# First-layer attention: values for all queries at once in every second slot, instead of half of the queries in every slot

**Trace summary.** One profiled execution on the slowest core, in us unless ns is written; L12 is line 12 of the kernel. 1 busy time (PEld: TensorE's weight loads), 2 busy tenths in 40 slices (PEclk: granted clock), 3 DMA queues, 4 the chain that ended last, 5 costly groups with the idle time before them and its releaser, 6 DMA issues.

```text
span 1187.8 us, 20011 instructions
## 1 busy us (share of the span) xinstructions
PE 1122.9 (95%) x7168; PEld 578.0 (49%) x7168; DVE 839.2 (71%) x1818; ACT 785.1 (66%) x1778; POOL 105.2 (9%) x171
## 2 busy tenths in 40 slices
PE   4799999999998999999999999989999999999897
PEld 1334443445454354554544564435455556555454
DVE  4888989856754487666576877766757767887763
ACT  3177777687665676677577757775766786676661
POOL 6110111112121010000000000000000000000000
PEclk9999999899989999999999999999999999999999
DMA  3312231303310000000000000000000000000000
GB/s 100 97 47 47 67 73 43 86 17 88 80 35 3 1 2 1 1 1 1 1 2 1 1 1 1 1 1 9 2 1 1 1 1 1 1 1 2 1 9 18
DMA packets 17481, 25.10 MB, mean 21 GB/s; under 512 B 5352, under 2 KB 9448, under 8 KB 17000
## 3 DMA queue, kind: packets, MB, share of 16 engines
q1 hardware_dynamic: 15912, 22.00, 7.2%
q0 software_dynamic: 1472, 1.82, 0.5%
HBM read 7.72 MB, written 1.05 MB: 7 GB/s over the span
## 4 chain that ended last, share of the span: by engine, by line
PE 83%; DVE 7%; ACT 6%; issue 2%; POOL 1%; DMA 1%; SPq 0%; ACTq 0%; DVEq 0%; POOLq 0%
PE ps_a L1012 14%; PE ps_o L1056 10%; PE ps_g L791 9%; PE ps_o L988 8%; PE ps_b L1026 6%; PE ps_a L967 4%; PE ps_o L1060 4%; PE ps_b L944 4%; PE ps_g L801 3%; PE ps_g L824 3%; PE ps_g L901 3%; PE ps_b L1035 2%; PE ps_g L923 2%; PE ps_a L944 2%; DVE neg L1417 2%
## 5 line engine op out<-in xcount | busy, mean ns | idle before, releaser
L1428 DVE TENSOR_REDUCE neg_max<-ps_a 128x2 f32<-128x1024 f32 (+1 forms) x192 | 207.2, 1079 | 103.5 <-PE ps_a L1012 103.3
L1132 ACT ACTIVATE p_t<-ps_a 128x512 f32<-128x512 f32 (+1 forms) x384 | 207.8, 593 | 95.4 <-PE ps_a L967 93.0
L1177 ACT ACTIVATE p_t<-ps_b 128x512 f32<-128x512 f32 x320 | 177.8, 602 | 84.3 <-PE ps_b L1026 39.1
L1012 PE MATMUL ps_a<-k,q 64*128 64x512 f32 (+1 forms) x1024 | 196.6, 480 | 2.4 <-ACT p L1156 2.4
L1156 ACT ACTIVATE p<-ps_a,neg_max 128x512 f32<-128x512 f32 x256 | 175.3, 703 | 2.7 <-DVE neg_max L1428 2.3
L1026 PE MATMUL ps_b<-ident_r,p_r 128*128 128x128 f32 x1024 | 129.5, 270 | 0.1
L1026 PEld LDWEIGHTS ps_b<-ident_r,p_r 128*128 128x128 f32 x1024 | 98.5, 141 | 60.4 <-issue 56.4
L791 PE MATMUL ps_g<-h_t,w 128*128 128x512 f32 x214 | 123.1, 658 | 4.3 <-DVE q_parts L1371 2.8
L1012 PEld LDWEIGHTS ps_a<-k,q 64*128 64x128 f32 x1024 | 75.6, 186 | 100.8 <-issue 85.2
L1056 PE MATMUL ps_o<-p_t,v 128*64 128x512 f32 x512 | 124.0, 605 | 0.0
L1439 DVE TENSOR_SCALAR p<-p,r_sum 128x512 f32<-128x512 f32 x256 | 117.4, 501 | 4.5
(11 more groups left out here) (158 smaller groups left out, 1488.4 us busy)
## 6 DMA issues: line engine op xcount, KB each, us to landing
q<-q_parts SPq DMA_DIRECT2D x128, 64.0 KB, 2.1
k<-k_parts SPq DMA_DIRECT2D x64, 64.0 KB, 2.0
w<-wimg_dram SPq DMA_DIRECT2D x2, 1024.0 KB, 5.3
k<-k_parts SPq DMA_DIRECT2D x64, 19.2 KB, 1.8
w<-wimg_dram SPq DMA_DIRECT2D x1, 1088.0 KB, 5.6
xs<-x_dram POOLq DMA_DIRECT2D x4, 256.0 KB, 4.5
out_dram<-xs SPq DMA_DIRECT2D x4, 256.0 KB, 2.2
w<-wimg_dram SPq DMA_DIRECT2D x1, 960.0 KB, 5.2
```

What stands on the lines that cost most here:

```text
L1012: last = pe.matmul(ps_a[:, 2 * (n % 2) + e, nk * pp:nk * pp + nk], q1[64 * e:64 * e + 64, par, pp, 128 * i:128 * i + 128], k1[64 * e:64 * ...
L1132: act.activation(p_t[0:kn, m % NPT, 2 * pp + e, :], ps_a[0:kn, bank_exp(r, n), :], ACT.Exp).then_inc(exp0_done[e], 1)
L1177: act.activation(p_t[:, 2 * par + half, :, cols], ps_b[:, half, :].rearrange("k (n q) -> k n q", n=4), ACT.Copy).then_inc(pt_copied, 1)
L1428: dve.tensor_reduce(neg_max[:, n % NR, :, 0:np_], ps_a[:, banks, 0:np_ * nk].rearrange("q e (p k) -> q e p k", p=np_), AX.X, ALU.max, nega ...
```

**Old kernel.**

| | before |
|---|---|
| median of 3 runs | 1190.58 us (1189.2 to 1192.35) |
| the profiled execution | 1189.66 us |
| its span | 1187.8 us |
| TensorE busy | 1122.9 us, 95% of the span |
| VectorE busy | 839.2 us, 71% |
| ScalarE busy | 785.1 us, 66% |
| granted TensorE clock, mean | 0.989 |
| values of the first layer, self attention | from 60.6 to 264.5 us |
| values of the first layer, cross attention | from 265.9 to 407 us |

**Computes.**

```python
def _mha(q_in, kv_in, wq, bq, wk, bk, wv, bv, wo, bo):     # first layer, HEADS = 16, HD = 8
    q = (q_in @ wq.T + bq).reshape(b, -1, HEADS, HD).transpose(0, 2, 1, 3)
    k = (kv_in @ wk.T + bk).reshape(b, -1, HEADS, HD).transpose(0, 2, 1, 3)
    v = (kv_in @ wv.T + bv).reshape(b, -1, HEADS, HD).transpose(0, 2, 1, 3)
    scores = jnp.einsum('bhqd,bhkd->bhqk', q, k) * HD ** (-0.5)
    p = jax.nn.softmax(scores, axis=-1)
    o = jnp.einsum('bhqk,bhkd->bhqd', p, v)
    o = o.transpose(0, 2, 1, 3).reshape(b, -1, WIDTH)
    return o @ wo.T + bo

h = _layernorm(x, ln1_g, ln1_b)
x = x + _mha(h, h, sa_wq, sa_bq, sa_wk, sa_bk, sa_wv, sa_bv, sa_wo, sa_bo)
h = _layernorm(x, ln2_g, ln2_b)
x = x + _mha(h, context, ca_wq, ca_bq, ca_wk, ca_bk, ca_wv, ca_bv, ca_wo, ca_bo)
```

**Patch.** All 512 queries of a slice are multiplied in the slot that had the first half; the slot after it has none. The semaphore of the values counts slices instead of halves. In the timetable, a job of self attention (and a layer norm) from slot 28 on, other than the small transpose "mt", is put only in slots with an odd number.

```diff
         def place(at, job, step=2, odd=0):
             x = 2 * at + odd
-            while x in jobs0:
+
+            while x in jobs0 or (step == 2 and odd == 0 and at >= 28 and job[0] != "mt" and x // 2 % 2 == 0):
                 x += step
...
     for r in range(FIRST_1):
-        for half in range(2):
-            i = g - T0[r] - 3 - half
-            if 0 <= i < steps0(r) and i % 2 == 0:
-                g4, rest = divmod(i, group_steps(r))
-                found.append((r, g4, rest // 2, half))
+        i = g - T0[r] - 3
+        if 0 <= i < steps0(r) and i % 2 == 0:
+            g4, rest = divmod(i, group_steps(r))
+            found.append((r, g4, rest // 2))
...
-            def values0(r, g4, kt, half):
+            def values0(r, g4, kt):
...
-                cols = slice(256 * half, 256 * half + 256)
                 for j in range(4):
                     col = 27 * (4 * h2 + j) + 9 * gi
-                    last = pe.matmul(ps_o[32 * j:32 * j + 32, cols], v0[a][:, q % 2, kt, col:col + 32],
-                                     p_t[:, n % NPT, j, cols], start=gi == 0 and kt == 0 and half == 0,
+                    last = pe.matmul(ps_o[32 * j:32 * j + 32, :], v0[a][:, q % 2, kt, col:col + 32],
+                                     p_t[:, n % NPT, j, :], start=gi == 0 and kt == 0,
                                      stop=gi == 1 and kt == key_tiles(r) - 1, skip_group_check=True)
                 last.then_inc(values0_done, 1)
...
-                    act.wait_ge(values0_done, 2 * (m - NPT + 1))
+                    act.wait_ge(values0_done, m - NPT + 1)
```

More of the change, by code:

```diff
@@ L617, in wait_values0 @@
         def wait_values0(eng, r):
-            eng.wait_ge(values0_done, 2 * slice_index(r, 3, key_tiles(r) - 1) + 2)
+            eng.wait_ge(values0_done, slice_index(r, 3, key_tiles(r) - 1) + 1)
         def wait_exponents(eng, r):
@@ L975, in values0 @@
                 h2, gi = divmod(g4, 2)
[L976 to L984, removed]
-                cols = slice(256 * half, 256 * half + 256)
+                if kt == 0 and g4 == 0:
+                    wait_taken(pe, ("v", r, 0))
+                if kt == 0 and gi == 0 and half_index(r, h2) > 0:
+                    pe.wait_ge(o_ext_copied, half_index(r, h2))
+                for e in range(2):
+                    pe.wait_ge(exp0_done[e], first_step0(r) + group_steps(r) * g4 + 2 * kt + 2)
                 for j in range(4):
                     col = 27 * (4 * h2 + j) + 9 * gi
-                    last = pe.matmul(ps_o[32 * j:32 * j + 32, cols], v0[a][:, q % 2, kt, col:col + 32],
-                                     p_t[:, n % NPT, j, cols], start=gi == 0 and kt == 0 and half == 0,
+                    last = pe.matmul(ps_o[32 * j:32 * j + 32, :], v0[a][:, q % 2, kt, col:col + 32],
+                                     p_t[:, n % NPT, j, :], start=gi == 0 and kt == 0,
                                      stop=gi == 1 and kt == key_tiles(r) - 1, skip_group_check=True)
@@ L1095, in _ @@
                         product(job)
-                for r, g4, kt, half in values0_at(g):
-                    values0(r, g4, kt, half)
+                for r, g4, kt in values0_at(g):
+                    values0(r, g4, kt)
                 if values_at(g, False):
@@ L1136, in copy_values0 @@
                 n = half_index(r, h2)
-                act.wait_ge(values0_done, 2 * (slice_index(r, 2 * h2 + 1, 0) + key_tiles(r)))
+                act.wait_ge(values0_done, slice_index(r, 2 * h2 + 1, 0) + key_tiles(r))
                 if n > 0:
```

**Forecast.** The prediction took TensorE and VectorE together to set the pace in self attention. A 10 us loss less 4 us of gain, with cross attention at nothing, made 6 us slower: 1196.5 us, between 1179 and 1209 us.

**Effect.** Change in run time: +0.5%.

The changed kernel takes 1194.59 us (median of 20 runs, 1192.91 to 1205.63), the kernel before 1190.87 us (20 runs, 1189.2 to 1194.74): 3.7 us between the medians; the ratio over all executions is 1.005, 95% interval 1.0038 to 1.0062. It is slower by 0.3 to 0.6 per cent. The profiled execution took 1199.28 us, its span 1197.5 us.

A forecast was written before the change was run, and what follows sets the result against it.

The forecast's parts named there:

- All values at once take about 1.0 us instead of 1.14 us: Values on TensorE: whole in one slot about 1.0 us instead of 1.14 us, 0.14 us less on each of 96 slices.
- A chain through the banks of the maxima sets 2.9 us a pair: Self attention: values, next score product, its reduce and the freed bank of maxima take 2.9 us a pair of slots.
- VectorE alone sets 2.6 us a pair before; half of the pairs lose 0.3 us each, 10 us: Self attention: VectorE's reduces set 2.6 us a pair; about half of 64 pairs, without long job, lose 0.3 us each, 10 us.
- The pairs with a long job gain 4 us: Self attention, pairs with a job: the free slot takes it up and VectorE starves less, 4 us of gain.
- Cross attention comes to nothing: Cross attention: 32 x 0.14 us of gain against some waits in a chain through ScalarE and two exponent banks, net nothing.
- The slots keep their number, as nearly all jobs stand in odd slots already: Timetable: the number of slots stays the same, since nearly all jobs already stand in odd slots.
- the other side: Rival: TensorE, busy 56.54 of 60 us, sets the pace almost everywhere; most of 13 us gained, 1179 us; faster, chance 0.29.

**Why the prediction was right, and where it was not.**

The prediction was 1196.5 us, slower by over 0.3% with a chance of 0.54. The kernel took 1194.59 us against 1190.87 us, ratio 1.005 (1.0038 to 1.0062).

The main cause. With the values of a slice at once, every second slot of self attention lasts 1.0 us longer than its neighbour, and three PSUM banks of maxima and three of exponents don't bridge that. In this kernel a product waits until its bank has been read, the reader waits for the product behind the long values, and so the slots close two loops through TensorE: one through VectorE's reduces (1.00 + 0.53 + 0.75 + 0.65 = 2.93 us a pair of slots) and one through ScalarE's exponents (1.00 + 0.33 + 0.49 + 0.65 + 0.43 = 2.90 us). With half of the values in each slot a pair took 2.51 us. Self attention went from 205.3 to 214.9 us. In the changed kernel with the reduces cut to an eighth of their elements it stayed at 214.8 us (some 7 us of that lost to a stretch at half clock), some 14 us more at full clock than the 193.2 us of the kernel before with the same cut; with the exponents cut it was 210.5 us, and with both cut 193.6 us, 5.5 us above the kernel before with the same cuts. No run gave the maxima or the exponents more banks, so what those would bring is not shown.

Point by point:

- *All values at once take about 1.0 us instead of 1.14 us.* The size is right: 1.00 us in the timeline, 0.14 us saved on a slice. Its working was not: it took 1.06 - 0.57 for 0.45 us, where it is 0.49 us, and with that the values would take 1.06 us and save 0.08 us. The 256 further columns took 0.43 us, as the projection is no exact measure of them; two slips cancelled, and this is luck.
- *A chain through the banks of the maxima sets 2.9 us a pair.* Right: 2.93 us. It was taken for the only one in self attention. The runs showed an equal one through ScalarE there; I had looked for that only in cross attention, where two banks serve the exponents. As the loops run side by side, the size of the loss was not touched by the omission, but a remedy at VectorE alone would not have undone it: with the reduces cut in both kernels the changed one took 1186.94 us and the one before 1174.9 us.
- *VectorE alone sets 2.6 us a pair before; half of the pairs lose 0.3 us each, 10 us.* This term was mis-sized. The pairs took 2.51 us, and with the reduces cut to an eighth 2.47 us, so TensorE and VectorE stood nearly level, and the loss is 0.39 us a pair. It falls on 36 pairs, those with no job or one small transpose: 13.9 us instead of 10 us. Seven pairs with four transposes took 20.5 us before and after.
- *The pairs with a long job gain 4 us.* Too much: the 18 pairs with long jobs or a layer norm's transposes, at full clock in both kernels, went from 72.0 to 70.1 us. Most of that came from the new places of five jobs: with the old places put back the eight pairs concerned took 33.7 us, 1.6 us more than the 32.1 us before the change, and not 30.7 us.
- *Cross attention comes to nothing.* It gains some 2.5 us: with whole values there alone, and halves in self attention, the kernel took 1187.67 us, ratio 0.9967 (0.9953 to 0.9981), and cross attention 132.5 us against 134.6 us. Pairs with long jobs went from 91.1 to 86.4 us, those with hardly any from 24.3 to 27.2 us. Where the granted clock of that stretch was the same 0.97, it took 133.2 us with half values and 130.7 us with whole ones.
- *The slots keep their number, as nearly all jobs stand in odd slots already.* Right: five jobs moved, and with their old places put back self attention was 1.9 us longer.
- *Not forecast: the clock.* The sum by the stages is 13.9 - 1.9 - 2.5 = 9.5 us, and at an equal mean clock the spans differ by about 9 us. The ratio says 6 us and the medians 3.7 us, as the changed kernel was granted a median clock of 0.993 and the kernel before 0.989.

So the mechanism, a loop through the banks, was foreseen, and that the total came so near the forecast is in part luck: a loss taken too small and a gain taken too large met a gain in cross attention and a higher clock that weren't foreseen.

The busy shares argued for the other side: TensorE was busy 95% of self attention (195.91 of 205.3 us), which looks like 9 us to be had from 64 slices. The Trainium skill, "Perfetto Trace Analysis", section Identifying the Most-Contended Engine, says that matmul busy time is not a good measure of how close TensorE is to its limit. The trace agrees: with reduces and exponents cut, the kernel before made the same products in 188.1 us, less than the 195.91 us for which TensorE counted as busy in the uncut kernel, of which a stretch at half clock explains 3.4 us at most. And what TensorE had to spare was not what the change cost: the changed kernel is busy 192.65 of 214.9 us, less work and more time.

**What to carry to other kernels.**

Merging two equal pieces of work into every second slot saves their fixed cost, but the buffers between engines must then bridge the longest slot: add up the loop from the freed buffer through the long slot, the product, its latency and its reader, and compare it with what two slots take now. Do that for each set of buffers: loops side by side hide one another, and an experiment that shortens one of them shows little (here 214.9 to 210.5 us with the exponents cut), where shortening both gave 193.6 us. When the jobs of a timetable move as well, compare stretches that hold the same jobs. Merge where other jobs already fill the slots in between (here cross attention, 0.3% faster by itself), not where one engine waits for another in every slot.

**What the runs showed of the hardware.**

Products of 32-bit floats with 256 moving columns on four 32-column tiles stood 0.57 us from their start to the next product, with 512 columns 1.00 us: the fixed part is 0.14 us.

The granted clock of single executions of one kernel differs, and the time with it: the changed kernel's spans were 1191.1 us at 0.994, 1197.3 to 1197.5 us at 0.989 and 1200.2 to 1200.4 us at 0.984, 0.9 us for each 0.001. The records show it at its two levels only, 1.00 and 0.5 (2.4 and 1.2 GHz), in stretches of 3.4, 6.8 and once 17.1 us. Such a stretch came before the change in self attention, with TensorE busy 95%, and none after it with TensorE busy 90%; in the changed kernel with the reduces cut to an eighth, busy 92% (198.03 of 214.8 us), the longest of all came. But none came in self attention of the kernel before with the reduces cut, busy 96% (185.16 of 193.2 us), nor with reduces and exponents cut, busy 98% (184.07 of 188.1 us). What brings them stays open. The Trainium skill, "TensorE: Matmul & The Clock Gate", section Terms, puts the penalty of gated time at that time multiplied by one minus the granted share; by that rule 0.001 of the mean clock, about 2.4 us at half rate here, would cost 1.2 us, an estimate. The runs show 0.9 us, a little less.
